# A transformer layer on eight cores: attention scores issued for two steps at a time, weight loads in quarters, a third value buffer

**Trace summary.** How to read it: one execution, slowest core, us unless ns; L and a number is a source line. 1 busy time by engine, 2 the same in 40 slices (tenths; PEclk the granted TensorE clock), 3 DMA queues, 4 the chain that set the end, 5 groups by cost and what they waited for, 6 DMA issues and landing times.

```text
span 2733.3 us, 47134 instructions; the slowest of 8 cores (2715.9 to 2733.3 us)
## 1 busy us (share of the span) xinstructions
PE 2620.7 (96%) x15328; PEld 1138.1 (42%) x15328; DVE 1533.6 (56%) x2278; ACT 1300.7 (48%) x1891; POOL 405.6 (15%) x615
## 2 busy tenths in 40 slices
PE   6999999999999879999997999899999999999998
PEld 3444444444444334333343333333444444444443
DVE  2088567567566446574746665574446346346344
ACT  5252452452451235677872558895252352342340
POOL 2120010010010133222223322221000000000000
PEclk9999999999999999999999999999999999999999
DMA  9986775775675553544255551435743453453641
GB/s 174 194 285 158 195 211 126 195 209 127 188 177 131 165 142 121 164 138 112 98 159 145 158 168 56 129 114 177 212 154 94 138 162 97 142 158 92 205 146 39
DMA packets 244075, 413.87 MB, mean 151 GB/s; under 512 B 113968, under 2 KB 118096, under 8 KB 236672
## 3 DMA queue, kind: packets, MB, share of 16 engines
q1 hardware_dynamic: 201200, 276.90, 35.2%
q0 software_dynamic: 42640, 133.95, 19.0%
HBM read 328.46 MB, written 92.54 MB: 154 GB/s over the span
## 4 chain that ended last, share of the span: by engine, by line
PE 85%; DMA 7%; DVE 4%; issue 2%; ACT 2%; POOL 1%; SPq 0%; DVEq 0%; ACTq 0%; POOLq 0%
PE pw L476 22%; PE pw L717 15%; PE pw L996 15%; PE pw L1343 12%; PE pw L1432 5%; PE pw L1460 5%; PE pw L1045 2%; PE pw L1017 2%; PE pw L1341 2%; PE pw L677 2%; ACT ae L1554 1%; PE pw L1482 1%; DMA den<-arcp 1%; DMA aden<-au 1%; PE pw L1474 1%
## 5 line engine op out<-in xcount | busy, mean ns | idle before, releaser
L1554 ACT ACTIVATE ae<-pw,anegc 128x1024 bf16<-128x1024 f32 (+1 forms) x576 | 595.6, 1066 | 297.6 <-PE pw L1432 176.6
L996 PE MATMUL pw<-f3lnt,f3wfc 128*128 128x512 bf16 x2048 | 444.6, 379 | 0.9 <-DMA f3wfc<-wfcb 0.9
L717 PE MATMUL pw<-f1lnt,f1ring 128*128 128x512 bf16 x1648 | 357.2, 379 | 0.0
L1067 ACT ACTIVATE f3r<-pw 128x512 f32<-128x512 f32 x256 | 152.9, 597 | 356.3 <-PE pw L996 356.0
L996 PEld LDWEIGHTS pw<-f3lnt,f3wfc 128*128 128x128 bf16 x2048 | 200.2, 98 | 242.7 <-issue 1.6
L746 ACT ACTIVATE f1r<-pw 128x512 f32<-128x512 f32 x256 | 153.0, 598 | 275.0 <-PE pw L717 246.7
L1343 PE MATMUL pw<-alnt,awqk 128*64 128x512 bf16 x1792 | 240.2, 386 | 16.3 <-DVE aq L1621 10.0
L717 PEld LDWEIGHTS pw<-f1lnt,f1ring 128*128 128x128 bf16 x1648 | 161.2, 98 | 194.2
L1432 PE MATMUL pw<-aq,ak 64*128 64x512 bf16 (+3 forms) x1280 | 218.5, 356 | 11.8 <-ACT ae L1554 9.3
L1460 PE MATMUL pw<-ae,av 128*64 128x512 bf16 (+3 forms) x1280 | 216.2, 368 | 0.2 <-ACT ae L1554 0.2
L1674 DVE TENSOR_TENSOR aes<-ae 128x1024 bf16<-128x1024 bf16 x192 | 141.7, 738 | 111.0 <-ACT ae L1554 110.0
(11 more groups left out here) (164 smaller groups left out, 3366.2 us busy)
## 6 DMA issues: line engine op xcount, KB each, us to landing
f3wfc<-wfcb SPq DMA_DIRECT2D x112, 512.0 KB, 4.6
f1ring<-wfcb SPq DMA_DIRECT2D x192, 256.0 KB, 6.6
x<-f1xr POOLq DMA_DIRECT2D x32, 512.0 KB, 7.7
awqk<-wqb SPq DMA_DIRECT2D x64, 256.0 KB, 2.9
awqk<-wkb SPq DMA_DIRECT2D x64, 256.0 KB, 2.8
awb<-wvb SPq DMA_DIRECT2D x16, 1024.0 KB, 6.5
ax<-x SPq DMA_DIRECT2D x32, 512.0 KB, 4.5
arb<-den POOLq DMA_DIRECT2D x128, 128.0 KB, 3.3
```

Source lines behind the costliest of these rows:

```text
L717: x = pe.matmul(PB[fk % 4], w, lnt1(i)[:, dk * TOK:(dk + 1) * TOK], start=dk == 0, stop=dk == 7)
L996: x = pe.matmul(PB[fk % 4], w, t["lnt"][:, dk * TOK:(dk + 1) * TOK], start=dk == 0, stop=dk == 7)
L1067: a.activation(t["r"][n % 2][:], PB[fk % 4], AF.Relu).then_inc(f["h_relu"], 1)
L1554: a.activation(c3(ae[n % NE], 2)[:, :, u0:512], c3(PW[n % 2], 2)[:, :, u0:512], AF.Exp, bias=a_negc[w % 2][:, p:p + 1], scale=0.125).then_ ...
```

**Old kernel.**

| | before |
|---|---|
| time, median of 3 runs | 2737.6 us |
| the profiled execution's own time, its span | 2734.9 us, 2733.3 us |
| TensorE, VectorE, ScalarE busy | 96%, 56%, 48% of the span |
| granted TensorE clock, mean of each core | 0.986 to 0.990 |

**Reference program.**

```python
x = inputs                                   # (16, 2048, 1024) f32
x = x + 0.5 * ffn(layernorm(x), W_fc, W_proj)
x = x + attn(layernorm(x), W_q, b_q, W_k, b_k, W_v, b_v, W_o, b_o)
x = x + 0.5 * ffn(layernorm(x), W_fc, W_proj)

def attn(x):                                 # 16 heads of 64
    q, k, v = x @ W_q + b_q, x @ W_k + b_k, x @ W_v + b_v      # per head
    s = where(causal, q @ k.T / sqrt(64), -inf)
    return concat_heads(softmax(s) @ v) @ W_o.T + b_o

def ffn(x):                                  # 1024 -> 4096 -> 1024
    y = square(relu(x @ W_fc.T)) @ W_proj.T
    # five steps of a leaky integrate-and-fire unit fed by y
    return mean_of_the_five_spikes(y)
```

**Change tried.** In tiles 0, 1, 2, 4 and 5 TensorE issues the scores of steps s+1 and s+2 together at an even s, then the products with the values of two steps, then the filling of two steps. The exponentials have six buffers instead of five. The q and k weights of the first tile take seven buffers (four of them in the second input tile's memory, whose own load comes later), the 1 MB weight loads are issued in four quarters at steps that a table names, the residual rows are loaded at other steps, and the value copies have three buffers, with the denominators in a buffer of their own.

```diff
-NE = 5
+NE = 6
 LAG = 3
+PAIRED = (0, 1, 2, 4, 5)
...
+def together(w, s):
+    return w in PAIRED and s + 2 < steps_of(w)
...
-RECIP_AT = {min(_l + LAG + (4 if TILE_OF[min(_l + LAG, NSTEP - 1)] % TB else 2), NSTEP): _u for _u, _l in enumerate(LAST_OF)}
+RECIP_AT = {min(_l + LAG + (3, 6, 5, 5)[TILE_OF[min(_l + LAG, NSTEP - 1)] % TB], NSTEP): _u for _u, _l in enumerate(LAST_OF)}
...
+def turns_twice(w, s, done):
+    n = 0
+    for k in range(G0[w], G0[w + 1]):
+        if done < n + GROUPS[k][4] and n < UPTO[w][s + 1] and bank_of(k)[1] in ENDS[STEP0[w] + s] + ENDS[STEP0[w] + s + 1]:
+            return True
+        n += GROUPS[k][4]
+    return False
...
+X_AT = {_m: _n + (3, 4, 5, 5)[TILE_OF[_n] % TB] for _m, _n in NORM_AT.items()}
...
+QK_SLOT = [_s % 7 if _s < 16 else _s % 3 for _s in range(16 * NT)]
+QK_NTH = [QK_SLOT[:_s + 1].count(QK_SLOT[_s]) for _s in range(16 * NT)]
+QK_AFTER = {}
+for _s in range(7, 16 * NT):
+    QK_AFTER.setdefault(max(_r for _r in range(_s) if QK_SLOT[_r] == QK_SLOT[_s]), []).append(_s)
...
+def big_steps(s):
+    frm = WBIG[s - 3][2]
+    frm = END_OF[frm] + 1 if frm >= G0[0] else 0
+    by = END_OF[first_use(s) - 1]
+    us = STEP_US[TILE_OF[min(frm, NSTEP - 1)]]
+    gap = max(0.0, min(4.5 / us, (by - 12 / us - frm) / 4))
+    return [min(frm + int(k * gap), max(frm, by)) for k in range(4)]
+STEP_US = (3.3, 2.05, 1.46, 1.25, 3.8, 2.05, 1.27, 1.1)
+BIG_AT = {}
+for _s in range(3, NBIG):
+    for _q, _n in enumerate(big_steps(_s)):
+        BIG_AT.setdefault(_n, []).append((_s, _q))
...
-        awqk = [sb(ph, f"awqk{i}", [128, 1024], BF16) for i in range(3)]
+        awqk = [sb(ph, f"awqk{i}", [128, 1024], BF16)[:] for i in range(3)]
+        awqk += [alnt[1][:, i * 1024:(i + 1) * 1024] for i in range(4)]
...
-        au = [sb(ph, f"au{i}", [128, 1024], F32) for i in range(2)]
+        au = [sb(ph, f"au{i}", [128, 512], F32) for i in range(3)]
+        az = sb(ph, "az", [128, 512], F32)
...
+    def wbig_load(sp, s, q):
         name, hf, _ = WBIG[s]
-        sp.dma_start(out=awb[s % 3][:], in_=(d_wob if name == "wo" else d_wvb)[hf]).then_inc(wb_in[s % 3], 16)
+        sp.dma_start(out=awb[s % 3][:, 1024 * q:1024 * q + 1024],
+                     in_=(d_wob if name == "wo" else d_wvb)[hf][:, 1024 * q:1024 * q + 1024]).then_inc(wb_in[s % 3], 16)
...
-        for t in range(2):
-            for i in range(2):
-                sp.wait_ge(xn1_out[i], 32 * (t + 1))
-            for j in range(4):
-                alnt_part(sp, t, j)
-            for s in (0, 1, 2) if t == 0 else ():
-                wqk_load(sp, s)
+        for i in range(2):
+            sp.wait_ge(xn1_out[i], 64)
+        for j in range(4):
+            alnt_part(sp, 0, j)
+        for s in range(7):
+            wqk_load(sp, s)
...
-            wbig_load(sp, s)
+            for q in range(4):
+                wbig_load(sp, s, q)
...
-                pe.wait_ge(wqk_in[s % 3], 16 * (s // 3 + 1))
+                pe.wait_ge(wqk_in[QK_SLOT[s]], 16 * (QK_NTH[s] + (0, 0, 0, 1, 1, 1, 2)[QK_SLOT[s]]))
...
+                if together(w, s):
+                    if s % 2:
+                        continue
+                    scores(w, s + 1)
+                    scores(w, s + 2)
+                    if w and s < LAG:
+                        for r in range(s, min(s + 2, LAG)):
+                            attend(w - 1, attends_at(w - 1, steps_of(w - 1) + r))
+                    steps = [j for r in (s, s + 1) for j in attends_at(w, r) if j >= 0]
+                    late = len(steps) == 3 and not turns_twice(w, s, done)
+                    if steps and not late:
+                        attend(w, steps)
+                    while done < UPTO[w][s + 1]:
+                        next(fill, None)
+                        done += 1
+                    if late:
+                        attend(w, steps)
+                    continue
...
-            if n >= 2:
-                v.wait_ge(AS["att"], n - 1)
-            v.tensor_copy(au[n % 2][:, 0:512], PB[4]).then_inc(AS["u_out"], 1)
+            if n >= 3:
+                v.wait_ge(AS["att"], n - 2)
+            v.tensor_copy(au[n % 3][:], PB[4]).then_inc(AS["u_out"], 1)
 
         def z_copy(n):
             if PAIRS[LAST_OF[n]]:
                 v.wait_ge(AS["es_used"], PAIRS[LAST_OF[n]])
-            v.tensor_copy(au[n % 2][:, 512:1024], PB[5]).then_inc(AS["z_out"], 1)
+            if n:
+                v.wait_ge(AS["den_in"], 32 * n)
+            v.tensor_copy(az[:], PB[5]).then_inc(AS["z_out"], 1)
...
-        nb = 3
         def after(i):
 
-            nonlocal nb
             sp.wait_ge(AS["f_psum"], i + 1)
             if GROUPS[i][1] in "qk":
-                s = QK_BEFORE[i] + 3
-                if s < 16 * NT:
+                for s in QK_AFTER.get(QK_BEFORE[i], ()):
                     wqk_load(sp, s)
-            while nb < len(WBIG) and WBIG[nb - 3][2] <= i:
-                wbig_load(sp, nb)
-                nb += 1
...
+            if i == 13:
+                for j in range(4):
+                    alnt_part(sp, 1, j)
...
-        for n in range(3):
-            x_load(n)
...
+                if n in (8, 12, 16):
+                    x_load(n // 4 - 2)
+                for m in range(max(0, 4 * w - 8), 4 * w):
+                    if X_AT.get(m) == n:
+                        x_load(m + 3)
...
+                for b, q in BIG_AT.get(n, ()):
+                    wbig_load(sp, b, q)
...
-                for m in range(max(0, 4 * w - 8), 4 * w):
-                    if NORM_AT.get(m) == n - 5:
-                        x_load(m + 3)
```

More of the change, by code:

```diff
@@ L253, with first_use @@
 WBIG_AT[NT, "o"] = WBIG_AT[NT - 1, "o"]
-NBIG = len(WBIG)
+QK_SLOT = [_s % 7 if _s < 16 else _s % 3 for _s in range(16 * NT)]
[3 more added lines that the diff above has]
+    QK_AFTER.setdefault(max(_r for _r in range(_s) if QK_SLOT[_r] == QK_SLOT[_s]), []).append(_s)
+NBIG = len(WBIG)
+def first_use(s):
+    w, what = next(k for k, v in WBIG_AT.items() if k != (NT, "o") and s - v in (0, 1))
+    if what == "o":
+        return ONO[4 * (w - 1 if w < NT - 1 else NT - 3), s - WBIG_AT[w, what]]
+    return GNO[w, what, 0, s - WBIG_AT[w, what]]
+def big_steps(s):
[10 more added lines that the diff above has]
+        BIG_AT.setdefault(_n, []).append((_s, _q))
 def build_nc():
@@ L407, in build_nc @@
         "rcp_out", "rb_in0", "rb_in1", "att", "x_in0", "x_in1", "x_in2", "x_out0", "x_out1", "x_out2", "xn_out", "xn2_out")}
-    wqk_in = [sem(f"a_wqk_in{i}") for i in range(3)]
+    wqk_in = [sem(f"a_wqk_in{i}") for i in range(3)] + x0_in + [xs_in]
     wb_in = [sem(f"a_wb_in{i}") for i in range(3)]
@@ L1141, in wqk_load @@
         src = d_wqb if s % 2 == 0 else d_wkb
-        sp.dma_start(out=awqk[s % 3][:], in_=src[(s % 16) // 2]).then_inc(wqk_in[s % 3], 16)
-    def wbig_load(sp, s):
+        sp.dma_start(out=awqk[QK_SLOT[s]], in_=src[(s % 16) // 2]).then_inc(wqk_in[QK_SLOT[s]], 16)
+    def wbig_load(sp, s, q):
         name, hf, _ = WBIG[s]
-        sp.dma_start(out=awb[s % 3][:], in_=(d_wob if name == "wo" else d_wvb)[hf]).then_inc(wb_in[s % 3], 16)
+        sp.dma_start(out=awb[s % 3][:, 1024 * q:1024 * q + 1024],
+                     in_=(d_wob if name == "wo" else d_wvb)[hf][:, 1024 * q:1024 * q + 1024]).then_inc(wb_in[s % 3], 16)
     def att_first_loads(sp):
@@ L1360, in fill_pe @@
                     pe.wait_ge(AS[f"lnt_in{t % 2}"], 64 * (t // 2 + 1))
-                pe.wait_ge(wqk_in[s % 3], 16 * (s // 3 + 1))
+                pe.wait_ge(wqk_in[QK_SLOT[s]], 16 * (QK_NTH[s] + (0, 0, 0, 1, 1, 1, 2)[QK_SLOT[s]]))
                 for dk in range(8):
-                    x = product(ps, awqk[s % 3][:, dk * 128:(dk + 1) * 128], alnt[t % 2][:, dk * TOK:(dk + 1) * TOK],
+                    x = product(ps, awqk[QK_SLOT[s]][:, dk * 128:(dk + 1) * 128], alnt[t % 2][:, dk * TOK:(dk + 1) * TOK],
                                 dk == 0, dk == 7)
@@ L1369, in fill_pe @@
                 if a == 0:
-                    pe.wait_ge(wb_in[s % 3], 16 * (s // 3 + 1))
+                    pe.wait_ge(wb_in[s % 3], 64 * (s // 3 + 1))
                 for dk in range(8):
@@ L1739, in times @@
             g.wait_ge(AS[f"rb_in{n % 2}"], 32 * (n // 2 + 1))
-            g.tensor_tensor(att_of(w)[:, p * TOK:(p + 1) * TOK], au[n % 2][:, 0:512], arb[n % 2][:], OP.mult
+            g.tensor_tensor(att_of(w)[:, p * TOK:(p + 1) * TOK], au[n % 3][:], arb[n % 2][:], OP.mult
                             ).then_inc(AS["att"], 1)
@@ L1748, in att_pool @@
                 g.dma_start(out=a_den[n % 2][64 * hh:64 * hh + 64, :],
-                            in_=au[n % 2][64 * hh:64 * hh + 1, 512:1024].rearrange("o (p c) -> o p c", c=8)
+                            in_=az[64 * hh:64 * hh + 1, :].rearrange("o (p c) -> o p c", c=8)
                             ).then_inc(AS["den_in"], 16)
@@ L1828, in att_sp @@
         for m in range(NBLK - 12, NBLK - 4):
-            if NORM_AT.get(m, NSTEP) + 5 >= NSTEP:
```

(1 more changed line is left out.)

**Forecast.** The prediction took TensorE to bound tiles 0, 1, 2, 4 and 5 of the attention stage. Turns 26, waits 18 and clock 6, less 3 for the score buffers, made 47 us off 2737.6: 2690 us predicted, range 2664 to 2722.

**Outcome.** The edit hardly moved the run time (+0.26%).

The change moved the time by 0.3%, the wrong way: 2749.5 us (median of 20 runs) against 2741.1 us before (median of 20), ratio 1.0026, interval 1.0016 to 1.0035. Forecast were 2690 us.

The account below looks back on a forecast made before the run.

Parts of the forecast that it names:

- TensorE bounds the five tiles, so what leaves its sequence leaves the end: Attention stage, tiles 0, 1, 2, 4, 5: TensorE is the bound, busy 104 of 115 us in tile 1, 126 of 130 in tile 2.
- 119 turns saved at 0.22 us, 26 us: TensorE's trips between column and score tiling, about 0.22 us each: joining scores of two steps 119 times saves 26 us.
- 3 us for a pair needing both score buffers: Charge against the pairing: a tile 2 pair would last 2.7 us against two exponentials of 1.07 us, so only 3 us.
- 18 of 24 us of TensorE's waits go: TensorE's waits for query eviction (6.0 us), a weight load (5.9) and residual rows (12.1): 18 of 24 us counted as saved.
- 6 us of clock: Granted clock of 0.92 to 0.97 in those tiles: fewer pauses give back about 6 of some 24 us it costs.
- The strongest other side: ScalarE and TensorE wait 0.5 us in each of 119 pairs, old waits only move: about 2772 us; slower given 0.04.

**Why the prediction was wrong.**

**The main cause.** What TensorE saved by making the scores of two steps together it lost again waiting for ScalarE and VectorE. Against the kernel before, TensorE was busy 17.3 us less in the five paired tiles (478.8 to 461.5 us); its waits for exponentials and their masks grew from 0.7 to 22.6 us; and its other idle time, which was to shrink by 18 us, went from 46.3 to 49.5 us. That makes the five tiles 7.8 us longer, and the kernel came out at 2749.5 us against 2741.1 us, a ratio of 1.0026. With the pairing and a sixth exponential buffer alone on the old kernel, TensorE was busy 20.3 us less and waited 20.6 us more for exponentials and masks, 16.2 of them for exponentials. A pair fills both score buffers, so the second half of the next pair's scores can't be made before the pair's last exponential has ended. When one head of two was left out of the exponentials of full steps in tiles 1, 2 and 5, the pairing's cost of 6.4 us in these three tiles turned into a gain of 1.5 us. The rest of the change, buffers and loads without the pairing, made the five tiles 7.4 us longer (533.2 against 525.8 us) and brought the start of the attention stage forward. Two terms of the forecast therefore failed by about as much: the 3 us for the two buffers, by 19 us, and the 18 us of waits, by 21 us; the turns and the clock together gave 17 us where 32 were forecast.

**TensorE bounds the five tiles, so what leaves its sequence leaves the end: failed.** It was judged by averages of whole tiles, 126 of 130 us against 91 us for ScalarE in tile 2. That holds for the kernel before: there short exponentials left tile 2 at 126.9 us against 126.8. It doesn't hold for the changed one, which was to be judged by its own pairs: in a steady stretch of tile 2 a pair lasted 2.65 us, and from the start of its scores to the end of its second exponential there passed 2.72 us. A pair that has less filling than that, or that ScalarE enters late, can wait; on the slowest core TensorE waited ten times for exponentials in tile 2.

**119 turns saved at 0.22 us, 26 us: right in kind, mis-sized.** In a steady stretch of tile 2 two steps took 2.82 us unpaired and the same 11 pairs of matmuls 2.65 us paired, 0.17 us saved: the trip that a pair still makes costs 0.31 us, two single ones 0.48 us. TensorE's busy time fell 20.3 us with the pairing alone; weighted with the granted clock, 17.4 us of this are work and 2.9 us clock, so 0.15 us a pair. The Trainium skill, page "TensorEngine Tiling (Array Packing)", section "Key Properties", says that a change of tiling mode drains TensorE; this case agrees, with about 0.11 us for a turn into the score tiling, and as much back.

**3 us for a pair needing both score buffers: mis-sized, 22 us.** The waits for exponentials were 6.8 us in tile 2, 3.8 in tile 1 and 4.1 in tile 5, those for masks 4.8 us in tile 2. The estimate set a mean pair (2.7 us) against two bare exponentials (2.14 us): it left out the 0.60 us from the scores' start to the first exponential, and that pairs are not alike. At a change of the pair of heads in tile 2 the products of three steps came at once, ScalarE stood 1.43 us for a buffer and TensorE then 0.77 us for ScalarE. Not all of it is the exponentials' length: with the shortened ones TensorE still waited 10.0 us for exponentials in the five tiles instead of 16.9, and 5.5 us for masks instead of 4.4. What those waits come from wasn't tested.

**18 of 24 us of TensorE's waits go: failed.** The wait for residual rows fell in the mean from 12.4 to 3.4 us. The wait for a weight load in tile 0 fell from 4.7 to 2.2 us, but one of 3.8 us came in tile 5. The wait for the eviction in tile 1 grew from 5.4 to 9.9 us, and tile 4 had 7.8 us for VectorE's squares where it had 1.5 us. The step that failed is the reading that the eviction in tile 1 stood behind a copy that the two value buffers hold. In the kernel before, VectorE stood 8.31 us there for the landing of the denominators' 2 KB transfer, and its next instructions were the reciprocal and the eviction; the value copy came behind them. A third value buffer thus stood at a place that was not the one that released last. A second denominator buffer didn't help either (8.8 us left in tile 1), as the reciprocal waits for the same landing. The landings themselves got later: in that stretch of tile 1 they took 7.9 us on the slowest core, against 3.5 us before. With the weight loads put back in one piece at their old places the wait in tile 1 fell to several of 2 to 4 us, and the five tiles took 528.0 us instead of 533.6, in one execution in which two cores came to the stage 24 us late.

**6 us of clock: not seen.** Weighted by its busy time, the granted clock cost TensorE 13.5 us in the five tiles before and 13.9 us after. With the pairing alone it was 10.6 us, though TensorE's idle time had grown there too, so the clock didn't follow the sum of the pauses. The forecast's 24 us took the clock over the whole length of the tiles, idle time included; before, the mean granted clock was lowest in the two tiles with the largest share of idle time (0.927 in tile 0, 13% idle, and 0.931 in tile 4, 15% idle).

**The strongest other side**, 0.5 us of waiting in each of 119 pairs and the old waits only moved, had the mechanism on both counts, at a third of its size: 22 us of new waits are 0.18 us a pair.

What stays open: why tile 6, which isn't paired, is 3.5 us longer (a wait for masks, behind a VectorE operation that waited 5.2 us for a store, is seen there, and the tile is 1.5 us longer with the pairing alone, 0.8 with the rest alone); what, beside the quartered loads, makes the five tiles longer without the pairing, where the largest new wait, 10.9 us in the mean for evictions of values in tile 0, stands behind the denominators' landing; and what the later places of the reciprocal do, which were not tried by themselves.

**What to carry to other kernels.**

Batching two steps to spare a fixed cost uses up the double buffer between the two engines: before doing it, take one batch of the new order and add the other engine's work and the handoff, and compare this with the batch, not the tile's averages. Keep the tightest batch in view, not the mean one: here a mean margin of half a us a pair was counted, and 22 us of waits came. And where an in-order engine waits for a small transfer, look for the instruction that the trace shows waiting, and for what else needs the landing: another buffer ahead of it only moved the wait to the next instruction that needs it. A tile's length can also change because the mark that ends it moved; count the work between the marks.

**What the runs showed of the hardware.**

A 2 KB transfer landed in 2.2 us in the median of the attention stage before, on core 0, and in 7.9 us on the slowest core after, at 1016 to 1029 us, where the DMA engines were busy for over nine tenths in most slices, mainly with weight loads. A quarter of a weight load (256 KB, in rows of 2 KB) landed in 5.1 us in the median of the attention stage after, a whole one (1 MB, in rows of 8 KB) in 6.2 to 6.7 us before: a quarter of the bytes took four fifths of the time. The hardware queue's share of the DMA engines rose from 35.2 to 38.1% for the same 277 MB, and was back at 35.5% with the loads in one piece. The Trainium skill, page "Perfetto Trace Analysis", section "DMA Optimizations", says that larger transfers use the memory better and that splitting them helps where the DMA engines are idle; the trace agrees with the first, and in that stretch they were not idle.
